# One TensorE order for a fused attention, state-space and relation kernel: the next batch's attention product behind y, and a new home for B, C and the step sizes

**Trace summary.** One profiled execution on the slowest core, in us unless ns is written; L12 is line 12 of the kernel. 1 busy time (PEld: TensorE's weight loads), 2 busy tenths in 40 slices (PEclk: granted clock), 3 DMA queues, 4 the chain that ended last, 5 costly groups with the idle time before them and its releaser, 6 DMA issues.

```text
span 3760.9 us, 64659 instructions
## 1 busy us (share of the span) xinstructions
PE 3502.7 (93%) x20028; PEld 2903.9 (77%) x20028; DVE 2575.5 (68%) x7429; ACT 1770.9 (47%) x3625; POOL 1809.6 (48%) x2010
## 2 busy tenths in 40 slices
PE   5999999999999999999999999999699999999998
PEld 3777777777777777777777777777588888888887
DVE  4778787778778788787777887787534444444444
ACT  2555565556556555555555555555223233232322
POOL 2445445444544545454454445455345454554543
PEclk8999999999999999999999999999899999999999
DMA  3111111111111111111111111111055555555654
GB/s 99 35 34 45 39 34 37 40 40 34 45 39 34 37 41 39 34 45 39 34 36 39 42 34 45 39 34 36 19 189 194 190 194 194 196 194 191 194 193 133
DMA packets 165993, 301.82 MB, mean 80 GB/s; under 512 B 37376, under 2 KB 138240, under 8 KB 147776
## 3 DMA queue, kind: packets, MB, share of 16 engines
q0 software_dynamic: 38272, 196.40, 15.3%
q1 hardware_dynamic: 92864, 71.37, 6.2%
q10 hardware_dynamic: 34816, 33.56, 2.8%
HBM read 248.61 MB, written 52.65 MB: 80 GB/s over the span
## 4 chain that ended last, share of the span: by engine, by line
PE 68%; DVE 12%; issue 7%; POOL 7%; ACT 5%; SPq 0%; DMA 0%; DVEq 0%; ACTq 0%; POOLq 0%
PE bank L1271 13%; PE bank L1285 13%; PE bank L1062 12%; PE bank L1056 8%; PE bank L1225 6%; PE bank L1142 5%; POOL masks L443 3%; POOL row L429 2%; DVE conv L779 2%; DVE y L929 2%; PE bank L1167 2%; DVE y L934 2%; POOL rstd L429 2%; ACT L602 1%; PE bank L1102 1%
## 5 line engine op out<-in xcount | busy, mean ns | idle before, releaser
L699 ACT ACTIVATE decay<-bank,w_up 128x256 f32<-128x256 f32 x568 | 268.9, 473 | 700.0 <-PE bank L1271 700.0
L1056 PE MATMUL bank<-xn1T,w_in 128*128 128x256 f32 x2304 | 533.5, 384 | 32.3 <-ACT dt_ln L602 27.8
L1056 PEld LDWEIGHTS bank<-xn1T,w_in 128*128 128x128 f32 x2304 | 429.9, 191 | 101.5 <-ACT dt_ln L602 29.4
L1271 PE MATMUL bank<-zs,w_up 128*128 128x256 f32 x2272 | 503.7, 380 | 0.6 <-ACT zs L564 0.6
L1285 PE MATMUL bank<-w_dn,decay 128*128 128x256 f32 x2272 | 502.1, 379 | 0.0
L779 DVE SCALAR_TENSOR_TENSOR conv<-bank,conv_w,conv 128x255 f32<-128x255 f32 (+2 forms) x960 | 461.1, 480 | 33.0 <-ACT conv L569 0.4
L1271 PEld LDWEIGHTS bank<-zs,w_up 128*128 128x128 f32 x2272 | 432.8, 191 | 60.0 <-issue 0.9
L1062 PE MATMUL bank<-w_rel,hT 128*128 128x256 f32 x2048 | 469.6, 382 | 0.7 <-ACT hT L564 0.7
L1285 PEld LDWEIGHTS bank<-w_dn,decay 128*128 128x128 f32 x2272 | 426.2, 190 | 55.1
L443 POOL TENSOR_SCALAR masks<-adjt_sb 128x512 fp32r<-128x512 int32 x256 | 429.9, 1694 | 5.4
L1005 DVE TENSOR_TENSOR hT<-bank,w_dn 128x256 f32<-128x256 f32 x142 | 60.3, 425 | 536.1 <-PE bank L1285 536.1
(11 more groups left out here) (220 smaller groups left out, 6312.3 us busy)
## 6 DMA issues: line engine op xcount, KB each, us to landing
token_rows<-row SPq DMA_DIRECT2D x64, 258.0 KB, 2.6
adj_sb<-in_adj SPq DMA_DIRECT2D x64, 256.0 KB, 2.9
x_sb<-in_x ACTq DMA_DIRECT2D x64, 256.0 KB, 2.8
xT_sb<-in_xT ACTq DMA_DIRECT2D x64, 256.0 KB, 3.0
adjt_sb<-in_adjT SPq DMA_DIRECT2D x64, 256.0 KB, 3.0
out<-row SPq DMA_DIRECT2D x64, 256.0 KB, 2.2
w_in<-token_rows,idc POOLq DMA_INDIRECT x142, 4.8
out<-hT,ids POOLq DMA_INDIRECT x142, 2.4
```

The costliest lines, as they stand in the source:

```text
L699: nc.scalar.activation(hid(f), bank[f % 4][:, 0:GROUP], ACT.Relu, bias=b1[q % 2][:, f:f + 1]).then_inc(hid_ready, 1)
L1056: ins = mm(dst, w_in[:, k, first:first + P], xn1T[:, k, :], start=k == 0, stop=k == DK - 1)
L1271: ins = mm(bank[f % 4][:, 0:GROUP], w1[i][:, k, f * P:(f + 1) * P], xgT[:, k, :], start=k == 0, stop=k == DK - 1)
```

**Timings so far.**

- time, median of 3: 3761.22 us (3758.22 to 3763.49)
- the profiled execution, its time: 3762.64 us
- its span: 3760.9 us
- TensorE (PE) busy: 3502.7 us, 93%
- VectorE (DVE) busy: 2575.5 us, 68%
- ScalarE (ACT) busy: 1770.9 us, 47%
- GpSimd (POOL) busy: 1809.6 us, 48%
- the first 28 of 40 slices (the batches): PE busy: 90% or more in all but the first
- span by chain of waits: PE 68%, DVE 12%, issue 7%, POOL 7%, ACT 5%
- PE waits for DVE's xn (L1051), from 30 to 2680 us: 98.8 us in 126 waits
- PE waits for ACT's dt_ln (L1056), same stretch: 27.8 us in 26 waits
- PE waits for ACT's hT (L1142), same stretch: 12.4 us in 33 waits

**Task.**

```python
x = x + _L0_gnn_ref(_layernorm(x, axis=-1), adj, L0_gnn_W, L0_gnn_a)       # masked attention
x = x + _L0_ffn_ref(_layernorm(x, axis=-1), ...)                            # Mamba-2 block, chunk 256
x = x + _L1_gnn_ref(_layernorm(x, axis=-1), L1_gnn_adj, adj, weight, bias)  # 4 relations
x = x + _L1_ffn_ref(_layernorm(x, axis=-1), ...)                            # 8 experts, top 1

# attention
wh = h @ W;  e = leaky_relu((wh @ a1)[:, :, None] + (wh @ a2)[:, None, :])
h_prime = softmax(where(adj > 0, e, NEG_BIG), axis=2) @ wh
# Mamba-2 block
z, xBC, dt = split(x @ W_in);  xBC = silu(causal_conv(xBC, 4 taps));  xh, B, C = split(xBC)
dt = softplus(dt + dt_bias);  L = exp(segsum(dt * A))
Y = (C B^T * L) (xh * dt) + xh * D;  Y = rmsnorm(Y * silu(z));  out = Y @ W_out @ W_lin
# relation product
h = einsum('rbnm,bmd->rbnd', masks, x);  y = einsum('rbnd,rdo->bno', h, weight) + bias
```

**Change tried.** TensorE computes the attention product of the next batch behind the y product instead of that of this batch ahead of the masks product, so xT is loaded one step earlier. B, C and the step sizes are projected into bank 6 instead of bank 2; with this the last two chunks of z need no wait, and the wait for the convolution of B and C stands in front of the masks product. VectorE normalises the second stage's rows (xn2) ahead of the taps of B and C, and ScalarE copies them (xp) ahead of dt_ln. The masks product takes the high parts first. The exponents of heads 4 to 7 go between the two halves of the second `relate`, the transposes of prob follow them, and VectorE weighs all four pairs of heads ahead of the row sum. xn1 is transposed into bank 5 instead of bank 0. The last two steps of the loop are written out, so that the last batch loads no further xT.

```diff
@@ rounds
-            with eng.Fori(1, GROUPS - 2) as r:
+            with eng.Fori(1, GROUPS - 3) as r:
                 for i in range(GB):
                     step(GB * r + i + 2, GB * r + i + 1, GB * r + i, (r, i, GB))
+            for i in range(GB):
+                step(NB - GB + i, NB - GB + i - 1, NB - GB + i - 2, (GROUPS - 3, i, GB))
@@ ScalarE
-                    act.dma_start(xT[:], xt_v[b1_]).then_inc(xt_in, 16)
...
-                    v = bank[2][:, N:2 * N]
+                    v = bank[6][:, N:2 * N]
...
-                    act.wait_ge(dt_act, 3 * b2_ + 2)
-                    nc.scalar.activation(dt_ln[:], dt_exp[:], ACT.Ln, bias=1.0).then_inc(dt_act, 1)
                 if b3_ is not None:
                     act.wait_ge(xn2_ready, b3_ + 1)
                     need(act, h_made, 4 * b3_)
                     copy(xp[0][:], xn2[:]).then_inc(part_a, 1)
+                if b2_ is not None:
+                    act.wait_ge(dt_act, 3 * b2_ + 2)
+                    nc.scalar.activation(dt_ln[:], dt_exp[:], ACT.Ln, bias=1.0).then_inc(dt_act, 1)
...
                     act.wait_ge(rstd_ready[0], b1_ + 1)
                     act.wait_ge(wh_made, b1_ + 1)
+                    if not is_last(b1_):
+                        act.dma_start(xT[:], xt_v[b1_ + 1]).then_inc(xt_in, 16)
                     for t in range(T):
                         ins = nc.scalar.activation(s12[:, t, :], bank[t][:, D:WS], ACT.Copy, scale=rstd[0][:, t:t + 1])
...
-                    if h == 3 and b1_ is not None:
+                    if h == H - 1 and b1_ is not None:
                         act.wait_ge(prob_turned, b1_ + 1)
                         need(act, hp_made, b1_)
                         copy(probT[:], bank[0][:, :]).then_inc(probT_ready, 1)
@@ VectorE
+                if b3_ is not None:
+                    normalise(2, xn2, x2, xn2_ready, b3_)
                 if b2_ is not None:
                     dve.wait_ge(tap_ready, 3 * b2_ + 1)
-                    v.tensor_scalar(dt_pos[:], bank[2][:, N:2 * N], dt_b[:], 0.0, ALU.add, ALU.max)
+                    v.tensor_scalar(dt_pos[:], bank[6][:, N:2 * N], dt_b[:], 0.0, ALU.add, ALU.max)
                     taps(XB, b2_)
                 if b3_ is not None:
-                    normalise(2, xn2, x2, xn2_ready, b3_)
-                    if b2_ is None:
-                        remainder(b3_)
+                    remainder(b3_)
                 if b2_ is not None:
                     for c in range(XB):
...
-                        if c == 0 and b3_ is not None:
-                            remainder(b3_)
...
-                    weigh(range(0, 2), b2_)
+                    weigh(range(0, 4), b2_)
...
-                if b2_ is not None:
-                    weigh(range(2, 4), b2_)
@@ TensorE
+            def attend(b):
+
+                pe.wait_ge(xt_in, 16 * (b + 1))
+                need(pe, probT_ready, b)
+                need(pe, x1_ready, b)
+                for t in range(T):
+                    for k in range(DK):
+                        ins = mm(bank[t][:, 0:WS], xT[:, k, t * P:(t + 1) * P], w_gc[:, k, :], start=k == 0,
+                                 stop=k == DK - 1)
+                ins.then_inc(wh_made, 1)
...
-                    project(bank[2][:, 0:N], DIN + DIN)
+                    if b3_ is not None:
+                        need(pe, lg_in, b3_)
+                    project(bank[6][:, 0:N], DIN + DIN)
...
-                if b2_ is not None:
-                    pe.wait_ge(conv_ready, 15 * b2_ + 3)
-                    pe.wait_ge(dt_act, 3 * b2_ + 1)
                     for c in range(2, 4):
                         ins = project(bank[2][:, (c % 2) * N:(c % 2 + 1) * N], c * P)
                     ins.then_inc(proj_made, 1)
-                if b1_ is not None:
-                    pe.wait_ge(xt_in, 16 * (b1_ + 1))
...
-                    ins.then_inc(wh_made, 1)
-                if b3_ is not None:
-                    pe.wait_ge(part_v, b3_ + 1)
+                if b1_ is not None and isinstance(b1_, int) and b1_ == 0:
+                    pe.wait_ge(w_gc_ready, 1)
+                    attend(0)
+                if b3_ is not None:
+                    if b2_ is not None:
+                        pe.wait_ge(conv_ready, 15 * b2_ + 3)
+                        pe.wait_ge(dt_act, 3 * b2_ + 1)
+                    pe.wait_ge(part_a, b3_ + 1)
                     pe.wait_ge(masks_ready, b3_ + 1)
...
-                            for t in range(T):
-                                for part in range(2):
+                            for part in range(2):
+                                if d == 0 and c == 0 and part == 1:
+                                    pe.wait_ge(part_v, b3_ + 1)
+                                for t in range(T):
...
                 if b3_ is not None:
-                    relate(1).then_inc(gy_made, 1)
+                    relate(1, range(0, 2))
+                if b2_ is not None:
+                    expo(range(4, H), b2_, b1_)
                 if b1_ is not None:
...
                     ins.then_inc(prob_turned, 1)
-                if b2_ is not None:
-                    expo(range(4, H), b2_, b1_)
+                if b3_ is not None:
+                    relate(1, range(2, R)).then_inc(gy_made, 1)
...
+                if b1_ is not None and not is_last(b1_):
+                    attend(b1_ + 1)
                 if b3_ is not None:
                     pe.wait_ge(xn3_ready, b3_ + 1)
                     turn_pair(bank[7], xn3).then_inc(xn3_turned, 1)
                 if b1_ is not None:
                     pe.wait_ge(xn1_ready, b1_ + 1)
-                    turn_pair(bank[0], xn1).then_inc(xn1_turned, 1)
+                    turn_pair(bank[5], xn1).then_inc(xn1_turned, 1)
```

More of the change, by code:

```diff
@@ L341, in rounds, with is_last @@
                 step(i + 2, i + 1, i, (0, i, GB))
-            with eng.Fori(1, GROUPS - 2) as r:
+            with eng.Fori(1, GROUPS - 3) as r:
                 for i in range(GB):
                     step(GB * r + i + 2, GB * r + i + 1, GB * r + i, (r, i, GB))
+            for i in range(GB):
+                step(NB - GB + i, NB - GB + i - 1, NB - GB + i - 2, (GROUPS - 3, i, GB))
             step(None, NB - 1, NB - 2, (GROUPS - 2, 0, GB - 1))
             step(None, None, NB - 1, (GROUPS - 1, 0, 1))
+        def is_last(b):
+            return isinstance(b, int) and b == NB - 1
         def routed(g):
@@ L566, in tap @@
             def tap(c, b):
-                src = bank[2][:, 0:N] if c == XB else bank[3 + c // 2][:, (c % 2) * N:(c % 2 + 1) * N]
+                src = bank[6][:, 0:N] if c == XB else bank[3 + c // 2][:, (c % 2) * N:(c % 2 + 1) * N]
                 return nc.scalar.activation(conv[:, c, :], src, ACT.Identity, bias=conv_b[:, c:c + 1],
                                             scale=conv_w[:, c, TAPS - 1:TAPS])
+            act.dma_start(xT[:], xt_v[0]).then_inc(xt_in, 16)
             act.wait_ge(loads, 16 * len(small))
@@ L672, in step @@
                         act.wait_ge(proj_made, 5 * b2_ + 5)
-                    copy(xn1T[:], bank[0][:, :]).then_inc(xn1T_ready, 1)
+                    copy(xn1T[:], bank[5][:, :]).then_inc(xn1T_ready, 1)
                 if b2_ is not None:
@@ L1057, in project, with relate @@
                 return ins
-            def relate(t):
-                for r in range(R):
+            def attend(b):
[7 more added lines that the diff above has]
+                ins.then_inc(wh_made, 1)
+            def relate(t, relations=range(R)):
+                for r in relations:
                     for d in range(DK):
@@ L1099, in step @@
                     need(pe, yd_ready, 2 * b2_)
-                    project(bank[2][:, 0:N], DIN + DIN)
+                    if b3_ is not None:
+                        need(pe, lg_in, b3_)
+                    project(bank[6][:, 0:N], DIN + DIN)
                     for k in range(DK):
-                        ins = mm(bank[2][:, N:2 * N], w_dt[:, k, :], xn1T[:, k, :], start=k == 0, stop=k == DK - 1)
+                        ins = mm(bank[6][:, N:2 * N], w_dt[:, k, :], xn1T[:, k, :], start=k == 0, stop=k == DK - 1)
                     ins.then_inc(proj_made, 1)
@@ L1118, in step @@
                     ins.then_inc(proj_made, 1)
-                if b1_ is not None:
-                    pe.wait_ge(xt_in, 16 * (b1_ + 1))
[L1121 to L1124, removed]
-                    for t in range(T):
-                        for k in range(DK):
-                            ins = mm(bank[t][:, 0:WS], xT[:, k, t * P:(t + 1) * P], w_gc[:, k, :], start=k == 0,
-                                     stop=k == DK - 1)
-                    ins.then_inc(wh_made, 1)
+                if b1_ is not None and isinstance(b1_, int) and b1_ == 0:
+                    pe.wait_ge(w_gc_ready, 1)
+                    attend(0)
                 if b3_ is not None:
-                    pe.wait_ge(part_v, b3_ + 1)
+                    if b2_ is not None:
```

(5 more changed lines are left out.)

**Effect.** Run time stayed within half a per cent, down by 0.21%.

The changed kernel takes 3755.35 us (median of 20 executions, 3752.48 to 3757.40), the kernel before 3761.63 us (20 executions, 3757.11 to 3769.04) on the same chip. The ratio is 0.9979, 95% interval 0.9973 to 0.9985: faster by 0.21%, or 6.3 us. Lines named L... are from here on those of the kernel that the view belongs to.

What follows compares the result with a forecast made beforehand. TensorE was taken to bound the pipeline steps, about 81 us a pair. To the kernel before, 3761.63 us, came 5 us more over 31 pairs and 6 us for the clock: 3772 us, range 3725 to 3812.

Steps and rivals of the forecast that it cites:

- the attention product only moves a wait: Attention product moved behind y: fills 1.05 us wait for xn3 and 0.44 us for xn1; the hT wait swallows the gain.
- The wait of 0.37 us for the copies hT: Ahead of the masks product's second half: grows to about 2 us, since ScalarE's run from taps to copies isn't shortened.
- the late part of a step grows by 0.2 to 0.4 us: Behind y: the attention product, 1.9 us, fills the waits for xn3 and xn1, lengthening this part by 0.2 to 0.4 us.
- The sum over a pair: Two pipeline steps: 0.3 us less to 0.6 us more; over 31 pairs 9 us less to 19 more, middle 5 more.
- about 0.4 us come back in the step after routing: Step after routing: copy xp waited 0.77 us for xn2; about 0.4 us of this was to come back.
- The clock was given 6 us more: TensorE's clock: a single 2 us gap in every step can bring falls more often than today's gaps; 6 us more.
- The way to the other side: No idle time behind y, no clock falls: 53 us less, about 3715 us; chance 0.33 for faster by over 0.2%.
- the clock falls of the kernel before were put at 1.7 us a pair: TensorE at the lower clock level after the waits for xn3 and xn1: 1.7 us a pair, 53 us over 31 pairs.

**Why the prediction was wrong.**

The main cause of the 6.3 us: VectorE weighs all four pairs of heads while the relation product still runs, so the 1.83 us for two of the pairs no longer stand between the row sum and x1. The row sum starts 1.6 us later in the step, but row sum to x1 takes 2.06 us instead of 3.98 us, and the way from the first relation product to the last sums of y is 0.24 us shorter in every step. With this order alone put back in the changed kernel, a pair of steps without a clock fall went from 80.97 to 81.43 us (before: 81.47).

The order needs the earlier rows of the second stage beside it. With xn2 and xp alone put back to their old places the pair was 81.40 us, although row sum to x1 stayed at 2.06 us: in the routing step the last weighing then ran against a masks instruction of GpSimd and took 1.36 us instead of 0.95 us. On the kernel before, the order of the middle alone did the same (1.36 or 1.37 us in 29 of 30 routing steps): the step after routing was 0.22 us shorter, the one routing step without a fall that is like the others was 0.18 us longer. Its total, 0.9970 (0.9959 to 0.9980) of the kernel before, came for the most part from cheaper clock falls. The totals of these kernels don't part the causes, since the falls weigh as much as the steps: 0.9987 (0.9974 to 1.0001) with the middle order put back, 0.9932 (0.9919 to 0.9946) with the rows put back.

The prediction was 3772 us, slower by 0.3% with a range that held the measured 3755.35 us, and its direction was wrong. Point by point:

- That the attention product only moves a wait was right. The wait of 0.37 us for the copies hT was said to grow to about 2 us; it measured 2.1 and 2.3 us, and ScalarE's run from the taps to hT stayed at 6.71 us. With the product alone put back, a pair of steps without a clock fall was 81.03 us against 80.97 us. Its total was 0.9942 (0.9922 to 0.9962) of the kernel before, against 0.9979: in total the move cost time, through the clock (falls of 28.8 us in the changed kernel's trace, 21.9 us in this one's).
- That the late part of a step grows by 0.2 to 0.4 us was wrong, and this is the step that failed. From the first relation product to the last sums of y it shrank by 0.24 us in both steps of a pair. TensorE's own order was summed there, as if the end of the step followed its instructions; but behind y it follows VectorE. The reordering in the middle of the step (exponents inside the relation product, weighing ahead of the row sum) had no term in the sum at all. It was to be read from the rows of VectorE behind the relation product: a weighing of 1.83 us between the row sum and x1, and waits of 1.09 us for the product and 2.33 us for the exponentials ahead of it. The sum over a pair was 0.3 us less to 0.6 us more; it measured 0.50 us less, 15 us over 60 steps where 5 us more were expected. A smaller term was at nothing too: in the step after routing the relation product starts 0.19 us earlier, where TensorE no longer waits about 1.05 us for dt_ln ahead of the last chunks of z (27.8 us in 26 waits before).
- That about 0.4 us come back in the step after routing through the earlier rows was right in what it named and wrong in what it is worth. The copy xp waits 0.34 instead of 0.77 us and hT comes 0.41 us earlier there, but TensorE then waits for VectorE's step sizes (26 waits, 7.7 us). With the rows alone put back that step stayed at 40.46 us (changed: 40.44 us); the routing step grew by 0.41 us instead, by the one longer weighing.
- The clock was given 6 us more. The falls cost 24.4 us before and 28.8 us after in the 60 steps, 4.4 us more: right in size, though not as reasoned, since the falls did not come more often. There were fewer of them (19 for 24) but dearer ones. Before, they began 33.6 to 35.6 us into a step, around the output projection, part of which waited for y anyway; now they begin 11.7 to 12.4 us into it and slow the masks product's second half, on which everything waits (3.55 us instead of 2.12 us).
- The way to the other side, that the falls go away, did not come true, but the runs show that it was open: with both first-half masks products computed twice, 1.9 us more TensorE work in every step, the falls were gone and the ratio was 0.9920 (0.9904 to 0.9937), against 0.9979 for the change. Its size was not right: the clock falls of the kernel before were put at 1.7 us a pair, 53 us in all, from the mean clock behind one pair of gaps. They cost 24.4 us in the 60 steps, as only 24 steps had one and part of the slowed work waited anyway.

So in the profiled executions the change holds a gain of 15 us by shorter steps, pays 4.4 us of it for dearer falls, and loses another 3.4 us outside the 60 steps. Left open: in the routing step the last sums of y come 0.24 us earlier and the step is only 0.07 us shorter; the rest goes where the loop turns, where the next step's first projection starts 0.64 us behind the last sums' start instead of 0.45 us. That loss stood as well with the attention product, the middle order or the rows put back, so it belongs to none of these. Why it comes wasn't tried. Nor was it tried which part of the change makes the relation product start earlier in the step after routing.

**What to carry to other kernels.**

Filling an idle slot of the busiest engine gains only if the end of the stage follows that engine. Look for an instruction that stands unhidden on the chain that feeds its next wait, and move it into a time in which its own engine waits; then look whether it meets another engine in the new place. A gap that was moved is not the same gap: count what the clock does behind it, and whether the slowed instructions are ones that everybody waits for. When a program's falls of the clock scatter its time by 10 us or more, compare the lengths of undisturbed steps beside the total, or two edits with opposite effects look like none. Count how many steps are undisturbed: the median of two out of 30 was off by 0.2 us a pair here.

**What the runs showed of the hardware.**

- More work made the kernel faster: 16 more matmuls in every step, 1.9 us, took away a gap of 2.1 to 2.3 us and with it all 19 falls of the clock in 60 steps. Half of that work did the same.
- The length of a gap alone doesn't decide. Single gaps of 1.2 to 1.6 us ahead of the masks product's second half brought no fall in the 60 steps of two kernels; gaps of 1.05 and 0.44 us behind y, with transposes of 0.66 us between them, brought 24 in the kernel before. Nor did gaps of 2.1 to 2.3 us always bring one: 19 in 60 steps.
- One and the same program took from 3733.16 to 3755.67 us in six executions with the attention product put back (granted clock 0.975 to 0.984), while the kernel with the rows put back, in whose trace no fall stands in the 60 steps, stayed within 1.4 us over five.
- A weighing on VectorE (one instruction, two inputs, 128x768 f32) takes 0.95 us, and 1.36 us where it starts 0.53 us inside a masks instruction of GpSimd. GpSimd's power of 128x2 values behind the row sum takes 0.72 us in the changed kernel, 1.32 us in the mean before, with VectorE weighing beside it, and 1.33 us again with the middle order put back.
